# Two halves of a token number in one moving operand, and one-hot operands with elements 4 bytes apart, in the routing of a mixture-of-experts block

## What was changed

The one-hot operands of a chunk used to be laid out as [element, 8 columns], so that the elements of one column are 16 bytes apart; they are now [4 pairs of columns, element, 2 columns], with elements of one column 4 bytes apart. The scaled operands (low and high) lie side by side in one tile `values`, and one matmul per column with a moving operand of 144 columns replaces two of 72. The low part is now the column number (1 to 64 from `numbers`), the high part twice the partition number, multiplied by 32 after the sum. The operands of VectorE become 4-dimensional, innermost 2 elements; the number of elements in each operation stays. The tables of iota numbers on GpSimd shrink from 8 copies to 2. The expert names are found with one tile to a partition (two small operations on 128 partitions), turned into a row by one matmul after chunk 0, and written as integers by ScalarE after its chunk 1.

```diff
--- before.py
+++ after.py
@@ -27,6 +27,7 @@
 NP = NS // 2
 RING = 4
 QC = 8
+QK = QC // 2
 NQC = NQ // QC
 PAD = 16
 LIMIT, ALPHA = 7.0, 1.702
@@ -159,13 +160,14 @@
         xn1 = [sb(f"xn1_{h}", [P, 2, 2, H + 2], F32R) for h in ("hi", "lo")]
         cst = sb("cst", [P, NCONST], F32)
         ones = sb("ones", [P, P], BF16)
-        numbers = sb("numbers", [P, 4 * QC], BF16)
+        numbers = sb("numbers", [P, NQ], BF16)
         upper = sb("upper", [P, P], BF16)
         logit = sb("logit", [P, NT, E], F32)
         gate = sb("gate", [P, TOPK, NT], F32)
         gidx = sb("gidx", [P, NS], U32)
         sidx = sb("sidx", [P, NS], U32)
         expert = sb("expert", [1, NS], I32)
+        name_col = sb("name_col", [P, E], F32)
         small = sb("small", [P, 48], F32)
         bst = sb("bst", [P, 2, 6], F32)
         sbmv = sb("sbmv", [P, 8], F32)
@@ -192,8 +194,8 @@
 
 
         raw = area(3136, 2, 1536)
-        iotaS = area(2048, P, QC, dt=BF16)
-        iotaJ = area(2560, NS, QC, dt=BF16)
+        iotaS = area(2048, P, 2, dt=BF16)
+        iotaJ = area(2560, NS, 2, dt=BF16)
 
         xn_r = area(0, 2, 2, H)
         xTf = area(1024, 2, 2, KC, P)
@@ -267,6 +269,7 @@
                 self.logits, self.logit_sb = s("logits"), s("logit_sb")
                 self.mask, self.prefix, self.gap, self.gates = s("mask"), s("prefix"), s("gap"), s("gates")
                 self.hot_tile, self.hot, self.hot_hi = s("hot_tile"), s("hot"), s("hot_hi")
+                self.name_col, self.names_T, self.names = s("name_col"), s("names_T"), s("names")
                 self.hot_used, self.routed = s("hot_used"), s("routed")
                 self.gathered = [s(f"gathered_{k}") for k in range(RING)]
                 self.scattered = [s(f"scattered_{k}") for k in range(RING)]
@@ -300,7 +303,8 @@
 
         def hot(b):
             at = 3136 + b * 1376
-            return (area(at, P, QC, dt=BF16),) + tuple(area(at + 512 + 288 * n, NS, QC, dt=BF16) for n in range(3))
+            return (area(at, QK, P, 2, dt=BF16), area(at + 512, QK, NS, 2, dt=BF16),
+                    area(at + 800, 2, QK, NS * 2, dt=BF16).rearrange("p v k (j r) -> p v k j r", r=2))
 
 
         @block.sync
@@ -406,19 +410,16 @@
 
             pool.dma_start(wr[:, :, :], Wr.rearrange("(c p) e -> p c e", p=P)).then_inc(router_loaded, 16)
 
-            numbers_v = numbers[:, :].rearrange("p (n k) -> p n k", k=QC)
+            numbers_v = numbers[:, :].rearrange("p (n k) -> p n k", k=2)
 
             def make_iotas():
 
                 for k, (dst, n, pattern, base) in enumerate((
-                        (iotaS, P, [[1, P // 2], [0, QC]], 0),
-                        (iotaS, P, [[1, P // 2], [0, QC]], P // 2),
-                        (iotaJ, NS, [[1, NS], [0, QC]], 0),
-                        (numbers_v, 4, [[QC, 4], [1, QC]], 1))):
-                    n2 = pattern[0][1]
-                    st.done(nc.gpsimd.iota(iint[:, 0:n2 * QC], pattern=pattern, base=base, channel_multiplier=0))
-                    d = dst[:, base:base + n2, :] if n == P else dst[:, :, :]
-                    st.done(nc.gpsimd.tensor_copy(d, iint[:, 0:n2 * QC].rearrange("p (a b) -> p a b", b=QC)))
+                        (iotaS, P, [[1, P], [0, 2]], 0),
+                        (iotaJ, NS, [[1, NS], [0, 2]], 0),
+                        (numbers_v, NQ // 2, [[2, NQ // 2], [1, 2]], 1))):
+                    st.done(nc.gpsimd.iota(iint[:, 0:n * 2], pattern=pattern, base=base, channel_multiplier=0))
+                    st.done(nc.gpsimd.tensor_copy(dst[:, :, :], iint[:, 0:n * 2].rearrange("p (a b) -> p a b", b=2)))
 
             make_iotas()
             nc.gpsimd.memset(biases[:, :], 0.0).then_inc(bias_zeroed, 1)
@@ -583,9 +584,11 @@
                     act.wait_ge(l.hot_tile, ch + 1)
                     if ch >= 2:
                         act.wait_ge(l.hot_used, ch - 1)
-                    _, ht, _, high = hot(ch % 2)
-                    half = C_P + ch // (NQC // 2)
-                    nc.scalar.activation(high, ht, ACT.Copy, scale=cst[:, half:half + 1]).then_inc(l.hot_hi, 1)
+                    _, ht, values = hot(ch % 2)
+                    nc.scalar.activation(values[:, 1], ht, ACT.Copy, scale=cst[:, C_P:C_P + 1]).then_inc(l.hot_hi, 1)
+                    if ch == 1:
+                        act.wait_ge(l.names_T, 1)
+                        nc.scalar.activation(expert[:, :], ps[0:1, 5, 0:NS], ACT.Copy).then_inc(l.names, 1)
 
             def experts(l):
                 def x_hi(s, b):
@@ -786,12 +789,17 @@
                 for c in range(NQC):
                     pe.wait_ge(l.hot, c + 1)
                     pe.wait_ge(l.hot_hi, c + 1)
-                    hs, _, low, high = hot(c % 2)
+                    hs, _, values = hot(c % 2)
                     for k in range(QC):
                         first, last = c == 0 and k == 0, c == NQC - 1 and k == QC - 1
-                        nc.tensor.matmul(ps[:, 3, 0:NS], hs[:, :, k], low[:, :, k], start=first, stop=last)
-                        ins = nc.tensor.matmul(ps[:, 4, 0:NS], hs[:, :, k], high[:, :, k], start=first, stop=last)
+                        kk, r = k // 2, k % 2
+                        ins = nc.tensor.matmul(ps[:, 3, 0:2 * NS], hs[:, kk, :, r], values[:, :, kk, :, r],
+                                               start=first, stop=last)
                     ins.then_inc(l.hot_used, 1)
+                    if c == 0:
+                        pe.wait_ge(l.name_col, 1)
+                        nc.tensor.matmul(ps[0:1, 5, 0:P], name_col[:, 0:1], ident, start=True,
+                                         stop=True).then_inc(l.names_T, 1)
 
             names = [[pe.alloc_register(f"expert_{k}{u}") for u in range(2)] for k in range(RING)]
 
@@ -1129,29 +1137,29 @@
                 st.done(v.tensor_single_scalar(posi[:, 1, :], posi[:, 1, :], P - 1, ALU.bitwise_and))
                 st.done(v.tensor_copy(posb, posi))
 
-                row = slice(0, 1)
-                st.done(v.tensor_tensor(cmp[row, :, 1:E], before[row, None, 1:E].to_broadcast([1, NS, E - 1]),
-                                        iotaJ[row, :, 0:1].to_broadcast([1, NS, E - 1]), ALU.is_le))
-                st.done(v.tensor_reduce(nam[row, 0, :], cmp[row, :, 1:E], AX.X, ALU.add))
-                st.done(v.tensor_copy(expert[:, :], nam[row, 0, :]))
-
+                st.done(v.tensor_scalar(name_col[:, 1:E], before[:, 1:E], 2.0, cst[:, C_P:C_P + 1], ALU.mult, ALU.is_le))
+                v.tensor_reduce(name_col[:, 0:1], name_col[:, 1:E], AX.X, ALU.add).then_inc(l.name_col, 1)
 
                 if n == 0:
                     dve.wait_ge(raw_lo, E + 1)
                 for ch in range(NQC):
                     if ch >= 2:
                         dve.wait_ge(l.hot_used, ch - 1)
-                    hs, ht, low, _ = hot(ch % 2)
-                    cols = slice(ch * QC, (ch + 1) * QC)
-                    v.tensor_tensor(ht, iotaJ, posb[:, 0, None, cols].to_broadcast([P, NS, QC]),
+                    hs, ht, values = hot(ch % 2)
+
+                    def column(src, n):
+
+                        return src[:, ch * QC:(ch + 1) * QC].rearrange("p (k r) -> p k r", r=2)[:, :, None, :].to_broadcast(
+                            [P, QK, n, 2])
+                    v.tensor_tensor(ht, iotaJ[:, None].to_broadcast([P, QK, NS, 2]), column(posb[:, 0, :], NS),
                                     ALU.is_equal).then_inc(l.hot_tile, 1)
-                    v.tensor_tensor(hs, iotaS, posb[:, 1, None, cols].to_broadcast([P, P, QC]), ALU.is_equal)
+                    v.tensor_tensor(hs, iotaS[:, None].to_broadcast([P, QK, P, 2]), column(posb[:, 1, :], P), ALU.is_equal)
                     dve.wait_ge(l.hot_tile, ch + 1)
-                    v.tensor_tensor(low, numbers[:, None, ch % 4 * QC:(ch % 4 + 1) * QC].to_broadcast([P, NS, QC]), ht, ALU.mult).then_inc(l.hot, 1)
+                    v.tensor_tensor(values[:, 0], column(numbers[:, :], NS), ht, ALU.mult).then_inc(l.hot, 1)
 
                 dve.wait_ge(l.hot_used, NQC)
                 st.done(v.tensor_copy(nam[:, 1, :], ps[:, 3, 0:NS]))
-                st.done(v.scalar_tensor_tensor(out=nam[:, 1, :], in0=ps[:, 4, 0:NS], scalar=32.0,
+                st.done(v.scalar_tensor_tensor(out=nam[:, 1, :], in0=ps[:, 3, NS:2 * NS], scalar=float(NQ // 2),
                                                in1=nam[:, 1, :], op0=ALU.mult, op1=ALU.add))
                 st.done(v.tensor_scalar(nam[:, 0, :], nam[:, 1, :], 0.0, SKIP, ALU.is_equal, ALU.mult))
                 v.scalar_tensor_tensor(out=sidx[:, :], in0=nam[:, 1, :], scalar=-1.0, in1=nam[:, 0, :],
@@ -1160,6 +1168,7 @@
                 st.done(v.tensor_single_scalar(gidx[:, :], gidx[:, :], 1, ALU.logical_shift_right))
                 dve.wait_ge(l.gates, 1)
                 st.done(v.tensor_scalar(gate[:, :, :], gate[:, :, :], 0.5, None, ALU.mult))
+                dve.wait_ge(l.names, 1)
                 v.engine_nop().then_inc(l.routed, 1)
 
```

## What the kernel has to compute

```python
def moe_half(x, router_weight, gate_up_proj, gate_up_bias, down_proj, down_bias):
    h = layernorm(x).reshape(4096, 256)                 # T = 4096 tokens, H = 256
    logits = h @ router_weight                          # 8 experts
    top_vals, top_idx = top_k(logits, 2)                # 2 experts per token
    w = scatter(softmax(top_vals), top_idx)             # [T, 8], zero elsewhere
    gu = einsum('th,ehf->tef', h, gate_up_proj) + gate_up_bias
    gate = minimum(gu[..., ::2], 7.0)
    up = clip(gu[..., 1::2], -7.0, 7.0)
    act = (up + 1.0) * gate * sigmoid(1.702 * gate)
    down = einsum('tei,eih->teh', act, down_proj) + down_bias
    return x + 0.5 * einsum('te,teh->th', w, down)

def reference(x, ...):                                  # x is [1, 4096, 256], float32
    x = moe_half(x, ...)                                # layer 0
    x = x + attention(layernorm(x), ...)                # 16 heads, rotary, no softmax
    return moe_half(x, ...)                             # layer 1, the same weights
```

## The kernel as it stood

| | |
|---|---|
| time, median of 3 runs | 908.43 us (906.39 to 908.97) |
| the profiled execution's own time | 907.78 us |
| its span in the trace | 906.0 us |
| TensorE matmul busy | 677.3 us (75%), 4026 instructions |
| VectorE busy | 496.5 us (55%) |
| ScalarE busy | 303.8 us (34%) |
| GpSimd busy | 415.9 us (46%) |
| chain that ended last | TensorE 50%, VectorE 20%, issue 10%, DMA 7% |
| the low matmul (L792) in that chain | 2% |
| routing chunks in layer 0 | from 98.69 us to 117.86 us |
| routing chunks in layer 1 | from 596.35 us to 615.45 us |

### One profiled run, no edit

One profiled execution on the slowest core, in us unless ns is written; L12 is line 12 of the kernel. 1 busy time (PEld: TensorE's weight loads), 2 busy tenths in 40 slices (PEclk: granted clock), 3 DMA queues, 4 the chain that ended last, 5 costly groups with the idle time before them and its releaser, 6 DMA issues.

```text
span 906.0 us, 14142 instructions
## 1 busy us (share of the span) xinstructions
PE 677.3 (75%) x4026; PEld 569.2 (63%) x4027; DVE 496.5 (55%) x1096; ACT 303.8 (34%) x644; POOL 415.9 (46%) x423
## 2 busy tenths in 40 slices
PE   2474568898999889277777799566889989998900
PEld 2373547777777678255555589565777777787700
DVE  6477724444444434289998288672444444443448
ACT  2253213333333333134444234221333333333400
POOL 5264053556556563236667420005456666566310
PEclk9999999999999989779999699756999999999965
DMA  7552021222222221223331243102122222222159
GB/s 266 148 182 94 1 64 53 72 77 76 78 77 79 81 76 51 89 93 104 105 105 59 93 128 128 59 1 69 55 70 76 81 76 85 68 84 79 44 199 361
DMA packets 40954, 85.81 MB, mean 95 GB/s; under 512 B 10045, under 2 KB 17234, under 8 KB 40405
## 3 DMA queue, kind: packets, MB, share of 16 engines
q1 hardware_dynamic: 19688, 41.29, 13.7%
q0 software_dynamic: 13856, 35.69, 12.4%
q10 hardware_dynamic: 7376, 8.42, 2.6%
HBM read 51.76 MB, written 35.69 MB: 97 GB/s over the span
## 4 chain that ended last, share of the span: by engine, by line
PE 50%; DVE 20%; issue 10%; DMA 7%; another core or an unknown queue 6%; ACT 3%; POOL 2%; SPq 1%; DVEq 1%; POOLq 0%; ACTq 0%
PE ps L748 10%; PE ps L746 10%; PE ps L747 10%; PE ps L738 9%; PE ps L742 5%; DVE xs L1212 4%; DMA work<-y_dram 3%; DVE work L1033 2%; DMA xn_dram<-work 2%; PE ps L793 2%; PE ps L792 2%; DVE bst L1017 2%; PE ps L764 2%; DVE work L1189 2%
## 5 line engine op out<-in xcount | busy, mean ns | idle before, releaser
L738 PE MATMUL ps<-cst,work 128*128 128x128 f32 x832 | 139.9, 295 | 117.4 <-DVE work L1033 65.6
L467 POOL DMA_INDIRECT y_dram<-work,sidx x144 | 144.9, 1006 | 170.4 <-ACT work L613 138.4
L459 POOL DMA_INDIRECT work<-xn_dram,gidx x144 | 143.3, 995 | 170.4 <-DVEq L1163 124.9
L738 PEld LDWEIGHTS ps<-cst,work 128*128 128x128 f32 x832 | 103.6, 151 | 143.6 <-DVE work L1033 59.1
L746 PE MATMUL ps<-up_hi,xT_hi 128*128 x288 | 147.2, 511 | 0.6 <-issue 0.6
L742 PE MATMUL ps<-biases,ones 128*128 (+2 forms) x352 | 120.7, 343 | 23.6 <-DVE xT_lo L1228 15.8
L1180 DVE TENSOR_SCALAR work<-ps 128x256 f32<-128x256 f32 x144 | 60.8, 422 | 129.7 <-issue 65.2
L748 PE MATMUL ps<-up_hi,xT_lo 128*128 x288 | 117.6, 408 | 1.3 <-issue 1.2
L747 PE MATMUL ps<-up_lo,xT_hi 128*128 x288 | 118.1, 410 | 0.0
L1168 DVE TENSOR_TENSOR xT_lo<-ps,xT_hi 128x512 fp32r<-128x512 f32 x72 | 49.7, 690 | 110.2 <-ACT xT_hi L593 72.5
L606 ACT ACTIVATE work<-ps 128x256 f32<-128x256 f32 x144 | 55.7, 387 | 159.1 <-PE ps L748 86.2
(11 more groups left out here) (143 smaller groups left out, 1414.6 us busy)
## 6 DMA issues: line engine op xcount, KB each, us to landing
work<-y_dram SPq DMA_DIRECT2D x32, 512.0 KB, 4.2
xs<-L_attn_x SPq DMA_DIRECT2D x4, 1024.0 KB, 6.7
work<-L_ffn_gate_up_proj SPq DMA_DIRECT2D x8, 512.0 KB, 3.8
xn_dram<-work SPq DMA_DIRECT2D x16, 256.0 KB, 3.4
q_dram<-work ACTq DMA_DIRECT2D x16, 256.0 KB, 3.0
work<-q_dram SPq DMA_DIRECT2D x16, 256.0 KB, 2.7
xn_dram<-work ACTq DMA_DIRECT2D x16, 256.0 KB, 2.0
out<-xs SPq DMA_DIRECT2D x16, 256.0 KB, 5.5
```

What stands on the lines that cost most here:

```text
L459: pool.indirect_dma_start(xg[:, k, u, :], None, xn_dram[n], bass.IndirectOffsetOnAxis(ap=gidx[:, 2 * s + u:2 * s + u + 1], axis=0)).then_i ...
L467: pool.indirect_dma_start(y_dram[n], bass.IndirectOffsetOnAxis(ap=sidx[:, 2 * s + u:2 * s + u + 1], axis=0), ysb[:, k, u, :], None, bounds ...
L738: ins = nc.tensor.transpose(ps[:, bank, k:k + P], src[:, u, c * P:(c + 1) * P], ident)
```

## Measured

Change in run time: -2.3%.

| | before | after |
|---|---|---|
| median of 10 runs | 908.70 us (906.39 to 913.54) | 889.13 us (881.36 to 892.42) |
| ratio of the times, 95% interval | | 0.9769 (0.9737 to 0.9800) |
| the profiled execution's own time | 907.78 us | 891.94 us |
| its span | 906.0 us | 890.1 us |
| TensorE matmul busy | 677.3 us | 663.9 us |

The kernel is faster by 2.3%. The ratio on the 908.43 us of the first runs gives 887.4 us, just under the range that was forecast (889 to 899). Of the trace after, these are the groups of instructions from 93.8 to 108 us, with count, busy time, mean and idle time before them; they answer to the earlier trace rows.

What follows compares the result with a forecast made beforehand. The routing, which the experts stage waits for, was taken as bounded by TensorE's chunk matmuls, then VectorE. Chunks 7.0 plus names 1.2 make 8.2 us per layer, 16.4 from 908.4: 892.0; less 1 us of gain for the clock, 893 (889 to 899).

Steps and rivals of the forecast that it cites:

- TensorE sets the pace of the chunks before: Routing chunks: 128 small matmuls fill 17.7 us, 0.138 us each; VectorE waited 2.9 us and is held back by TensorE.
- The weight load, with its elements 16 bytes apart, sets the distance of 0.138 us between matmuls: Routing chunks: the weight load with spaced elements, rather than the 72 moving columns, probably sets the 0.138 us per matmul.
- Halving the matmuls brings 64 of them to 8.8 us, 1.1 us per chunk: Routing chunks: 64 matmuls at the old distance need 8.8 us; closer elements should keep 144 moving columns at about that.
- VectorE becomes the limit, with 1.35 us per chunk, and the chunks end after 12.2 us instead of 19.2: Routing chunks: VectorE starts one every 1.35 us; chunks end at 12.2 us against 19.2, 7.0 us less.
- The feared halving of VectorE's rate: Chunks: four-dimensional operands make them about 22 us, the kernel about 912 us; slower overall was given 0.03.
- The names save 1.2 us per layer: Expert names in the routing: about 1.6 us on one partition, two small operations 0.35, so 1.2 us less.
- One microsecond taken off for the clock after the routing: After the routing: a fuller clock may not come as much earlier as the stage does; 1 us taken off the gain.

## Looking back

### Why the prediction was wrong: the reason given for the chunks failed, and a gain outside them was missing

The forecast was 893 us (889 to 899), all of it won in the routing: most by halving the matmuls, whose pace the loading of spaced weights was thought to set, the rest by finding the names faster. The ratio of 0.9769 makes 887.4 us of the 908.43. The main cause of the measured gain is the spacing of the elements of the moving operand, and not the halved number of matmuls. With elements 16 bytes apart a matmul of 72 moving columns started 0.137 us after the last, and one of 144 columns 0.263 us; at 4 bytes 72 columns take 0.06 us and 144 take 0.12. With one matmul of 144 columns and the old spacing the kernel took 0.9968 of the time before, its chunks 18.5 us instead of 19.1. With everything as changed but two matmuls in place of one it took 0.977 of that time, the same as the whole change (0.9769), its chunks 12.1 and 12.3 us. With the whole change but for the spacing of the moving operand the chunks took 18.9 us. By the traces of the kernel before and the changed one, the chunks win 14.2 us, the names 2.6 and the start of the kernel 2.9, together 19.7; the medians differ by 19.6.

| kernel | chunks, layer 1 | us from matmul to matmul | ratio to the kernel before |
|---|---|---|---|
| before | 19.1 us | 0.137 (72 columns) | 1 |
| one matmul, all elements 16 bytes apart | 18.5 us | 0.263 (144) | 0.9968 |
| all as changed, moving operand 16 bytes apart | 18.9 us | 0.25 (144) | 0.9942 |
| all as changed, weights 16 bytes apart | 14.6 us | 0.12 (144) | 0.9873 |
| all as changed, but two matmuls | 12.3 us | 0.06 (72) | 0.977 |
| the whole change | 12.3 us | 0.12 (144) | 0.9769 |

Point by point:

- **TensorE sets the pace of the chunks before: right.** VectorE waited for it, and stopped waiting once TensorE was fast.
- **The weight load, with its elements 16 bytes apart, sets the distance of 0.138 us between matmuls: wrong.** This is the step that failed. The load of 146 ns and the distance of 0.137 us agreed in size, and so would 72 columns at 1.9 ns have, had they been looked at. One matmul of 144 columns at the old spacing told them apart: the load stayed at 146 ns and the distance doubled with the columns. With the weights alone at 16 bytes TensorE kept its 0.12 us.
- **Halving the matmuls brings 64 of them to 8.8 us, 1.1 us per chunk: the number came out by luck, and not by halving.** TensorE's 0.119 us per matmul is 144 columns at 1.2 GHz, and eight of them are 0.95 us. Had the load set the distance, the merge alone would have won about 7 us per layer; it won 0.6.
- **VectorE becomes the limit, with 1.35 us per chunk, and the chunks end after 12.2 us instead of 19.2: right.** They took 11.8 and 12.3 us. It came right although the cause was wrong, because TensorE needs 0.95 us per chunk where 1.1 had been worked out, and both are below VectorE's 1.34. The feared halving of VectorE's rate by four-dimensional operands with two inner elements did not come (451 and 684 ns as before). How the elements lie mattered here too: when the weights were written in pairs 16 bytes apart, the operation took 1105 ns and the chunks 14.6 us.
- **The names save 1.2 us per layer: right in size.** From their first operation to the first chunk it was 0.34 us with the change, and 1.63 with the names found on one partition again.
- **Left out: the smaller tables of numbers on GpSimd, 2.3 us at the start of the kernel and 2.9 by the routing.** The prediction put the whole gain in the routing and these tables at nothing, without a reason. This is what put the time below the range. But VectorE's first normalisation does not get through while GpSimd clears the biases: the pair took 5.02 us and ended just after the clearing, at 13.8 us, in the kernel before; it took 2.69 and ended at 11.5 with the change. With dummy operations that start the clearing 2.7 us later it took 5.14 us again, and the router's first reduction came at 78.8 us instead of 76.1. Of the 2.9 us at the router the hold so accounts for 2.3; the rest is within what kernels with the same start differ by there (76.1 to 76.7 us). The Trainium skill, GPSIMD Engine Reference, section Key points, says that GpSimd shares its SBUF interfaces with VectorE and that they contend when a VectorE instruction runs in a two-port mode or has two SBUF inputs. The trace agrees in that one `tensor_scalar` was held until the clearing ended; which of the two conditions it met, no run here shows.
- **One microsecond taken off for the clock after the routing: left open.** The prediction feared that the clock would not rise as much earlier as the stage came. In layer 0 it did: wide matmuls came down from 0.43 us apart to 0.24 at 122 us instead of 133, 11 us earlier, where the stage began 11.5 us earlier. In layer 1 it did not quite: the granted clock rose at 610 us instead of 628, 18 us earlier where the stage began 20.1 us earlier, and it fell again at 620 us. The lead at the end of the profiled execution is 15.9 us, while the routing and the start of the kernel explain 19.7; but the medians differ by 19.6, so ten runs show no such loss. The ten runs after the change lie between 881 and 892 us, and no run here isolates the clock.

With the start of the kernel added and nothing taken off for the clock, the sum is 8.6 + 8.2 + 2.9 = 19.7 us, where the prediction had 16.4 less 1. Most of that difference is the start of the kernel. The measured 19.6 is as close as it is partly by luck, since the leads come from one trace of each kernel.

On why 16 bytes between elements cost what they do, the Trainium skill, SBUF — State Buffer, section "Door 1: The DMA port swizzle", says that SBUF has lines of 16 bytes, and that at least two accesses in a line are needed for full bandwidth. The runs agree with that: one element per line took 1.83 ns per moving column, four per line 0.83. The same passage adds that bf16 may be strided by up to 8 elements for free, and 8 elements are these 16 bytes; here the measurement decides against it. Strides between 4 and 16 bytes were not tried, so that the line is the reason is argued and not shown.

### What to carry to other kernels

Before counting matmuls, divide the distance from one start to the next by the moving columns: 1.9 ns per column where the same matmul with elements 4 bytes apart takes 0.83 says that the operand's layout is the cost, and a layout with elements 4 bytes apart (pairs of bf16 innermost) serves both VectorE's fast writing and TensorE's reading, as long as the pairs lie next to each other. When a load and a move are of equal length in a trace, the trace of one kernel can't tell which of them sets the pace; change the size of one. And look at what a change does to GpSimd even where it is idle: an operation that ended 2.3 us earlier there released VectorE as much earlier at the very start of the kernel.

### What the runs showed of the hardware

- Moving bf16 columns with elements 16 bytes apart cost 1.8 to 1.9 ns each at a granted clock of 0.50 (layer 1, in the kernel before and with one matmul at the old spacing); at 4 bytes they cost 0.83 ns at that level, and eight matmuls of 144 columns went from 1.14 to 0.69 us when the granted clock was 1.00. No run had the spaced operand at the higher level in layer 1, so its cost there stays open.
- With the spaced moving operand the granted clock of layer 1 stayed at 0.50 through 18 us of matmuls without a gap, in the kernel before, the one with the merge alone and the one with the scaled operands apart. In the changed kernel, whose matmuls pause in every chunk, it rose to 1.00 for 3 us in the middle. It stayed at 0.50 in three of the kernels with a close moving operand as well (two matmuls, weights apart, names as before), so closeness does not always bring it.
- A weight load of 128 columns cost nothing that could be seen beside 72 moving columns: with a load before each, matmuls started 0.06 us apart, although the load's own record was 96 to 139 ns long.
- VectorE's two-input bf16 operation keeps its rate when pairs are read and written next to each other in four dimensions (684 ns for 1024 elements), and loses it when pairs are written 16 bytes apart (1105 ns; 662 instead of 451 ns for 576 elements). ScalarE's write of the same kind went from 773 to 812 ns only.
- A `tensor_scalar` of 256 float32 columns, otherwise 0.4 us long, took 4.7 us in the kernel before while a GpSimd memset that had started before it went on, and 2.6 us in the changed one, where the memset ended 2.3 us earlier. A reciprocal of VectorE (0.17 us) ran during the same memset unhindered.
